# An attention and mixture-of-experts block: the bias of the attention's output projection, and who adds it

## The chip, the cores and the metric

The kernel runs on one core of a Trainium2 chip. The metric is the device time of one execution in microseconds, and less is better. Engines are named as follows: TensorE (PE in the rows), VectorE (DVE), ScalarE (ACT), GpSimd (POOL), and SyncE (SP), which here issues most of the DMAs.

## The reference

32 sequences of 512 tokens with 256 features pass through an attention layer and a feed-forward layer with experts, each with a layer norm ahead of it and one behind it:

```python
x = x + _layernorm(_L0_attn_ref(_layernorm(x), Wq, bq, Wk, bk, Wv, bv, Wo, bo))
x = x + _layernorm(_L0_ffn_ref(_layernorm(x), router_w, router_bias, sw1, sw3, sw2, ew1, ew2))
# in _L0_attn_ref: 16 heads of 16 features, rotary embedding, softmax, then
    out = jnp.einsum('bhqk,bkhd->bqhd', attn, v).reshape(B, L, D)
    return out @ Wo.T + bo
# in _L0_ffn_ref: a shared gated unit plus the two best of 8 experts for each token
```

The change concerns the last line of the attention, `out @ Wo.T + bo`, where `bo` is a row of 256 values that is the same for every token.

## The kernel before

**Numbers.** A matrix in fp32 is held as two fp16 halves, high and low, and a product is three fp16 products that accumulate in one bank of PSUM (`three`, L767 to L772). Weights are scaled by `WS` = 64, so whoever reads a bank also divides by 64.

**Items and turns.** The work is cut into items with short names, and each engine runs its items in the order of a list written out by hand, `ORDER` (L83 to L106). `program` (L280) unrolls a list over the turns of a software pipeline. In one turn the engines work on three sequences in different stages: the projections of the next one (stage a), the attention of the present one (stage b), and the output projection, norms, router and shared unit of the previous one (stage c). "-1" behind a word says that the item is issued one turn early, so a "-1" item at the end of a list stands directly ahead of the items at its start. "+1" says one turn late. An engine takes its items strictly in order, so an item that waits holds all the items behind it.

The names that matter here:

- `A0` to `A31` are score products (L827) whose row maxima VectorE takes (`maxima`, L1635). `C0` to `C31` are the transposed score products (L841) whose exponentials ScalarE takes (`exps`, L1097). A and C share two pairs of banks in turn: each use waits until the use before the last one has been read, so TensorE can be only two of them ahead. `W0` to `W15` weight the values with the exponentials (L854), and `OT0` to `OT3` turn the result into token order.
- `AT0`, `AT1` transpose the attention's output, and ScalarE and VectorE split it into `cT_h` and `cT_l`. `WO0` and `WO1` are the output projection, two tiles of 128 tokens each (`tokens`, L788). ScalarE empties their banks into `tok` (L1037).
- `LNO1` is the norm's statistics on VectorE (`norm_stats`, L1285), with the power -1/2 on GpSimd (L1163). `LNO2` is the norm's application on ScalarE (L996, four tiles), with GpSimd adding the residual tile by tile (L1181). `LNC1`, `LNC2` are the same for the norm ahead of the feed-forward layer, and `LNC1` waits for GpSimd's additions. `LNA1`, `LNA2` (L1533) belong to the norm ahead of the next sequence's attention.
- `XT0`, `XT1` transpose the result for the router (`RT`, whose items `GA` to `GD`, `POS` and, once in four turns, the tile table `TAB` are small VectorE steps). `XL` on GpSimd makes the low half that XT1 transposes. `Q0` to `Q3`, `V0`, `V1` are projections, `S0` to `S7` and `DS0`, `DS1` the shared unit.
- `E0` to `E15` are places into which the expert tiles are dealt, up to 18 items in a turn: `EX` (transposes), `EU` (up), `ED` (down). The first expert tiles appear at turn 5.
- `LNF1`, `LNF2` finish a sequence: norm and addition of the residual (GpSimd, L1190, `LNF2`), then the store by SyncE. `CL` (SyncE) loads the next sum, for which GpSimd's `GY0` waits, and `GY0` stands ahead of `XL`. `PF` (SyncE), once in four turns, issues eight padding DMAs.

**Banks.** Three banks of PSUM take the results of the other items in turn, in the order in which TensorE issues them. `claim` (L774) waits until the reader of the bank's last result is done.

**The bias.** At the start GpSimd clears a tile and makes a "pick" matrix with ones in rows 0 and 32 (L1153 to L1158), and VectorE puts the high and low halves of 64 times `bo` into rows 0 and 32 of `bias16` (L1461 to L1469). TensorE's first instruction waits for that (L972). Then, for each of the four token tiles of a sequence, the product of pick and bias16 opens the accumulation:

```python
if bias:
    mm(dst[:, u * D:(u + 1) * D], pick16[:, :], bias16[:, 2, :], start=True, stop=False)
```

## Time and profile before

| | |
|---|---|
| three runs | 3338.4, 3342.3 (median), 3344.4 us |
| the profiled execution | 3343.7 us, span 3341.8 us |
| TensorE busy | 2939.4 us, 88% |
| VectorE busy | 2630.6 us, 79% |
| ScalarE busy | 2333.7 us, 70% |
| GpSimd busy | 1930.8 us, 58% |
| mean granted TensorE clock | 0.959 of full speed |

Busy times are sums over the span. The first 173.5 us fill the pipeline, and what follows 3054 us is the tail with the last group of expert tiles; between them lie 31 turns of 86 to 98 us, which are told apart by the starts of ScalarE's readings of WO0. An idle time behind an instruction's row stands in brackets with what ended it. A granted clock of 1.00 is 2.4 GHz, one of 0.5 is 1.2 GHz.

### The profile page before, as it was taken

Reading aid. Unit: us, or ns where it says so; the run is one execution under the profiler, and the core shown is the slowest. Engines: PE = TensorE matmul, PEld = TensorE weight load, DVE = VectorE, ACT = ScalarE, POOL = GpSimd, SP = SyncE. Lnnn points to the kernel's source line nnn. Section 1 sums busy time; section 2 is a strip of 40 time slices with the busy share of each in tenths; the row PEclk is TensorE's granted clock in tenths of the full one; section 3 lists DMA queues with packets and bytes.
Section 4 is the critical chain, followed back from the end, with each engine's and each line's share of the span. In section 5 each row is a group of like instructions: output and inputs, shape, how many; then the busy total and the mean of one; then the engine's idle time right before and its main releaser. Section 6 shows DMA issues by size and latency. Waiting matters only on the chain.

```text
span 3341.8 us, 63162 instructions
## 1 busy us (share of the span) xinstructions
PE 2939.4 (88%) x21952; PEld 1439.1 (43%) x21952; DVE 2630.6 (79%) x5343; ACT 2333.7 (70%) x3058; POOL 1930.8 (58%) x2088
## 2 busy tenths in 40 slices
PE   3788888999999998999899999999999999998560
PEld 1223334454444444444444444444444444444450
DVE  6798898888888897889888897889878897773233
ACT  0455556887778877887778877887778777887351
POOL 4143344545556666666666667666566756656525
PEclk7899999999999999999999999999999999998795
DMA  3123224334446556455555556455555655445784
GB/s 106 33 80 107 68 70 137 107 108 128 127 119 164 141 143 181 138 130 153 154 144 143 155 149 174 124 144 147 152 153 139 165 149 148 125 146 149 232 269 161
DMA packets 225244, 464.79 MB, mean 139 GB/s; under 512 B 35488, under 2 KB 111136, under 8 KB 223904
## 3 DMA queue, kind: packets, MB, share of 16 engines
q1 hardware_dynamic: 180960, 386.13, 39.2%
q0 software_dynamic: 42240, 67.27, 9.2%
q10 hardware_dynamic: 1728, 7.35, 0.6%
q8 instruction: 177, 2.90, 0.4%
q14 instruction: 139, 1.14, 0.1%
HBM read 270.42 MB, written 155.66 MB: 127 GB/s over the span
## 4 chain that ended last, share of the span: by engine, by line
PE 52%; DVE 25%; issue 6%; POOL 6%; ACT 5%; DMA 3%; SPq 2%; DVEq 0%; POOLq 0%; ACTq 0%
PE psum L770 26%; PE psum L854 9%; DVE negm L1635 8%; PE psum L827 6%; PE psum L841 5%; PE psum L809 3%; POOL x L1181 2%; DVE xin L1533 2%; DVE st L1290 2%; PE psum L942 1%; DMA ys<-yt 1%; POOL rstd L1163 1%; ACT probs L1097 1%; DVE vaug L1516 1%; DVE rope L1558 1%
## 5 line engine op out<-in xcount | busy, mean ns | idle before, releaser
L1635 DVE TENSOR_REDUCE negm<-psum 128x2 f32<-128x1024 f32 x1024 | 1232.4, 1220 | 276.6 <-PE psum L827 262.3
L1097 ACT ACTIVATE probs<-psum 128x1024 f32<-128x1024 f32 x1024 | 1024.8, 1024 | 464.4 <-PE psum L841 458.3
L854 PE MATMUL psum<-probs,vaug 128*32 128x512 f32 x4096 | 550.5, 614 | 2.7 <-ACT probs L1097 2.6
L827 PE MATMUL psum<-kS,qS 48*128 48x512 f16 x2048 | 394.6, 392 | 80.5 <-DVE negm L1635 60.0
L841 PE MATMUL psum<-qS,kS 50*128 50x512 f16 x2048 | 374.0, 386 | 47.1 <-DVE negm L1635 34.3
L1237 POOL DMA_INDIRECT xs<-xr,slots x256 | 255.7, 999 | 170.9 <-DVE xr L1578 119.3
L1163 POOL TENSOR_TENSOR rstd<-veps,minus_half 128x4 f32<-128x4 f32 x128 | 133.4, 1042 | 355.1 <-DVE veps L1297 354.9
L1269 POOL DMA_INDIRECT shd<-ys,places x184 | 287.8, 1564 | 81.3 <-issue 43.4
L1203 POOL CAST eh_h<-gel 128x512 f16<-128x512 f32 x161 | 99.3, 617 | 368.3 <-ACT gel L1076 367.0
L827 PEld LDWEIGHTS psum<-kS,qS 48*128 48x128 f16 x2048 | 94.8, 93 | 450.9 <-DVE negm L1635 193.5
L770 PE MATMUL psum<-xT,wbuf 128*128 128x256 f16 x1932 | 245.3, 278 | 17.2 <-DVE mrows L1597 16.2
L1209 POOL TENSOR_TENSOR rope<-rope 128x512 f32<-128x512 f32 x128 | 177.8, 1389 | 124.3 <-DVE rope L1558 124.0
L841 PEld LDWEIGHTS psum<-qS,kS 50*128 50x128 f16 x2048 | 90.7, 93 | 338.1 <-issue 200.5
L770 PE MATMUL psum<-wbuf,eh_h 128*128 128x256 f16 x1288 | 221.8, 274 | 13.2 <-POOL eh_l L1205 8.8
L770 PEld LDWEIGHTS psum<-xT,wbuf 128*128 128x128 f16 x1932 | 180.5, 99 | 71.1 <-issue 49.2
L770 PE MATMUL psum<-cT_h,w_hi 128*128 128x512 f16 x512 | 197.6, 386 | 0.8 <-DVE hid L1545 0.7
L1558 DVE SCALAR_TENSOR_TENSOR rope<-psum,bqk_sb,tabs_sb 64x512 f32<-64x512 f32 x256 | 191.9, 750 | 3.7
L770 PE MATMUL psum<-cT_l,w_hi 128*128 128x512 f16 x512 | 194.8, 381 | 0.0
L770 PE MATMUL psum<-cT_h,w_lo 128*128 128x512 f16 x512 | 194.8, 380 | 0.0
L1205 POOL TENSOR_TENSOR eh_l<-gel,eh_h 128x512 f16<-128x512 f32 x161 | 186.0, 1156 | 13.1
L1069 ACT ACTIVATE xT<-psum 128x1024 f16<-128x1024 f16 x184 | 187.0, 1022 | 4.6 <-PE psum L942 2.9
L1076 ACT ACT_TABLE_LOAD x136 | 174.5, 1283 | 2.4
(213 smaller groups left out, 6207.8 us busy)
## 6 DMA issues: line engine op xcount, KB each, us to landing
wbuf<-wexp SPq DMA_DIRECT2D x161, 512.0 KB
ys<-yt SPq DMA_DIRECT2D x184, 256.0 KB, 2.9
xt<-xs SPq DMA_DIRECT2D x161, 257.0 KB
xs<-xs SPq DMA_DIRECT2D x64, 257.0 KB, 3.6
xin<-x_dram SPq DMA_DIRECT2D x32, 512.0 KB, 5.9
qS<-rot_h SPq DMA_DIRECT2D x256, 64.0 KB
kS<-rot_h SPq DMA_DIRECT2D x256, 64.0 KB
x<-x_dram SPq DMA_DIRECT2D x32, 512.0 KB, 7.9
```

What stands on the lines that cost most here:

```text
L770: last = mm(dst, a, b, start=(begin and k == 0), stop=(k == n - 1))
L827: last = mm(pair(("A", seq, n))[:, u * L:(u + 1) * L], qS[rows_of, unit, j, qt * P:(qt + 1) * P], kS[rows_of, unit, j, :], start=True, sto ...
L841: last = mm(pair(("C", s.n, m))[:, u * L:(u + 1) * L], kS[rows_of, unit, j, kt * P:(kt + 1) * P], qS[rows_of, unit, j, :], start=True, sto ...
L854: last = mm(pv[32 * j:32 * j + 32, :], vaug[:, s.n % 2, kt, 4 * g + j, :], probs[:, n % 2, j, :], start=(kt == 0), stop=(kt == 3))
L1069: A(xT[:, t % 2, :, :, :].rearrange("p a b c -> p (a b c)"), bank(s, item).bitcast(F16), ACT.Identity).then_inc(done(s, item), 1)
L1097: A(flat(probs[:, n % 2, 2 * p:2 * p + 2, :]), pair(("C", s.n, m)), ACT.Exp, scale=SM).then_inc(exp_done, 1)
L1205: TT(eh_l[:, t % 2, :], gel[:, t % 2, :], eh_h[:, t % 2, :], ALU.subtract).then_inc(eh_lo_made, 1)
L1209: TT(rope[:, n % 2, 0, :], rope[:, n % 2, 0, :], rope[:, n % 2, 1, :], ALU.add).then_inc(rope_sum, 1)
L1237: nc.gpsimd.indirect_dma_start(out=xs, out_offset=bass.IndirectOffsetOnAxis(ap=slots[:, c % 2, k * NT + t:k * NT + t + 1], axis=0), in_=xr ...
L1269: nc.gpsimd.indirect_dma_start(out=shd[:, n % 2, t, :], out_offset=None, in_=ys[g], in_offset=bass.IndirectOffsetOnAxis(ap=places[:, n, k ...
L1558: last = V.scalar_tensor_tensor(rope[to:to + P // 2, n % 2, 1, :], src[of:of + P // 2, :], bqk_sb[of:of + P // 2, b], tabs_sb[of:of + P // ...
L1635: V.tensor_reduce(negm[:, qt, :, j], pair(("A", seq, n)).rearrange("p (a b) -> p a b", b=L), axis=AX.X, op=ALU.max, negate=True).then_inc( ...
```

## The change

The bias product goes, with the tiles that it read, and so do the instructions that made them. ScalarE's two readings of the output projection's banks become two instructions of VectorE that scale the bank, add the bias row (fp32, broadcast over the tokens) and write `tok`. All five lists of `ORDER` are written anew; each holds the same items as before, but for `WO0` and `WO1`, which move from ScalarE's to VectorE's. The number of switches between ScalarE's two function tables that the lists ask for is the same in both, 139 each way.

```diff
 ORDER = {
     "SP": (
-        "CL LNC2 E0 REP0 E1 E2 E3 E4 E5 MT1 E6 LNF1 E7 XA1-1 XR-1 E8 DS1+1 E9 REP1 E10 E11 E12 MT0 E13 PF "
-        "LNF2 E14 E15").split(),
+        "CL LNC2 E0 LNF1 REP0 E1 E2 E3 XA1-1 XR-1 E4 E5 MT1 E6 E7 REP1 E8 E9 E10 E11 DS1+1 MT0 E12 PF E13 E14 "
+        "E15 LNF2").split(),
     "PE": (
-        "A27 V1 C6 C7 E0 C8 A28 XT0 XT1 W3 XA0-1 C9 RT C10 E1 A29 S0 XA1-1 C11 E2 W4 A30 E3 W5 C12 C13 RK E4 "
-        "A31 E5 W6 C14 C15 MT1 DS1+1 E6 A0 A1 E7 A2 W7 A3 S1 A4 C16 E8 A5 Q0-1 A6 C17 S2 C18 A7 S3 C19 E9 A8 "
-        "W8 A9 C20 W9 A10 Q1-1 A11 C21 S4 C22 C23 W10 OT0 C24 E10 C25 E11 W11 A12 S5 A13 C26 S6 A14 W12 OT1 "
-        "C27 A15 S7 C28 A16-1 Q2-1 C29 W13 C30 C31 E12 E13 A17-1 A18-1 MT0 W14 W15 OT2 A19-1 OT3-1 E14 A20-1 "
-        "AT0-1 AT1-1 A21-1 E15 C0-1 WO0-1 A22-1 WO1-1 C1-1 Q3-1 C2-1 C3-1 W0-1 A23-1 DS0 C4-1 W1-1 C5-1 A24-1 "
-        "V0-1 A25-1 A26-1 W2-1").split(),
+        "E0 A25 A26 W2 C7 XT0 C8 A27 W3 XT1 XA0-1 C9 A28 RT C10 E1 XA1-1 A29 C11 W4 E2 S0 A30 A31 E3 W5 C12 "
+        "C13 RK E4 E5 C14 A0 W6 DS1+1 E6 MT1 C15 A1 E7 A2 W7 A3 S1 A4 C16 E8 A5 Q0-1 A6 C17 S2 C18 S3 C19 A7 "
+        "E9 A8 A9 W8 C20 W9 A10 Q1-1 C21 A11 S4 C22 OT0 C23 W10 A12 C24 E10 W11 C25 A13 E11 S5 S6 A14 C26 W12 "
+        "OT1 A15 C27 S7 C28 A16-1 Q2-1 C29 C30 W13 E12 C31 A17-1 MT0 W14 A18-1 W15 OT2 A19-1 OT3-1 E13 A20-1 "
+        "AT0-1 AT1-1 E14 A21-1 C0-1 E15 WO0-1 WO1-1 C1-1 Q3-1 DS0 C2-1 A22-1 V0-1 A23-1 W0-1 C3-1 V1-1 C4-1 "
+        "C5-1 W1-1 C6-1 A24-1").split(),
     "ACT": (
-        "WO1 C1 C2 C3 LNO2 C4 DS0+1 C5 LNC2 C6 C7 E0 C8 XT0 XA0-1 C9 GX C10 E1 G0 XA1-1 S0 C11 E2 E3 C12 C13 "
-        "E4 E5 C14 C15 DS1+1 E6 E7 C16 E8 C17 G1 C18 S2 C19 E9 C20 C21 S4 C22 C23 C24 C25 E10 E11 G2 C26 S6 "
-        "C27 C28 C29 C30 C31 E12 E13 G3 LNF2 E14 AT0-1 AT1-1 E15 C0-1 WO0-1").split(),
+        "LNO2 C3 DS0+1 C4 C5 C6 LNC2 C7 E0 C8 XT0 C9 XA0-1 G0 GX C10 E1 XA1-1 C11 E2 S0 E3 C12 C13 E4 E5 C14 "
+        "DS1+1 E6 C15 E7 C16 G1 E8 C17 C18 C19 S2 E9 C20 C21 C22 C23 S4 C24 E10 G2 C25 E11 S6 C26 C27 C28 C29 "
+        "C30 C31 E12 G3 E13 AT0-1 AT1-1 E14 E15 LNF2 C0-1 C1-1 C2-1").split(),
     "POOL": (
-        "LNA1-1 LNO1 LNO2 LNC1 GY0 XL E0 GY1 RA2 E1 CU E2 RA3 GY2 E3 E4 RC2 E5 GY3 E6 E7 SC0 RC3 SH0 E8 RA0-1 "
-        "E9 SC1 E10 SH1 RC0-1 LNF1 RA1-1 SH2 SC2 E11 RC1-1 E12 E13 SH3 SC3 E14 LNF2 E15").split(),
+        "LNO2 LNA1-1 LNC1 E0 GY0 XL GY1 RC2 E1 CU E2 RA3 GY2 E3 E4 RC3 E5 GY3 E6 E7 RA0-1 E8 E9 SH0 SC0 RC0-1 "
+        "SH1 SC1 RA1-1 RC1-1 E10 E11 SH2 RA2-1 LNF1 SH3 E12 E13 SC2 SC3 E14 E15 LNF2 LNO1-1").split(),
     "DVE": (
-        "LNA1-1 A22 LNO1 Q3 A23 LNC1 A24 A25 A26 A27 V0 V1 LNA2-1 XT1 A28 RT XA0-1 E0 GA E1 GB GC E2 A29 S0 "
-        "A30 XA1-1 GD POS A31 MC1 TAB MT1 A0 A1 A2 GK0 A3 A4 E3 E4 S1 E5 A5 A6 Q0-1 A7 S2 A8 A9 S3 A10 E6 A11 "
-        "Q1-1 S4 OT0 E7 LNF1 A12 E8 A13 S5 A14 GK1 S6 E9 A15 MC0 A16-1 E10 E11 E12 OT1 E13 S7 Q2-1 A17-1 MT0 "
-        "A18-1 OT2 OT3-1 E14 A19-1 A20-1 AT0-1 AT1-1 A21-1 E15").split(),
+        "LNA1-1 WO0 WO1 LNO1 Q3 A22 A23 LNC1 V0 E0 V1 A24 A25 A26 LNA2-1 A27 XT1 A28 RT XA0-1 E1 GA GB GC A29 "
+        "XA1-1 A30 A31 S0 GD MC1 POS A0 TAB E2 MT1 A1 E3 GK0 A2 A3 E4 A4 S1 A5 A6 E5 Q0-1 A7 A8 A9 S2 A10 S3 "
+        "A11 E6 Q1-1 OT0 A12 S4 E7 LNF1 A13 S5 A14 S6 A15 OT1 GK1 A16-1 MC0 S7 Q2-1 MT0 A17-1 E8 E9 A18-1 OT2 "
+        "E10 E11 OT3-1 A19-1 A20-1 AT0-1 AT1-1 E12 E13 A21-1 E14 E15").split(),
 }
...
-        bias16 = sb("bias16", [P, 3, D], F16)
-        pick16 = sb("pick16", [P, P], F16)
...
-                    if bias:
-                        mm(dst[:, u * D:(u + 1) * D], pick16[:, :], bias16[:, 2, :], start=True, stop=False)
...
-            pe.wait_ge(c_made, 8)
+            pe.wait_ge(c_made, 3)
...
-                elif item[:2] == "WO":
-                    tp = int(item[2:])
-                    wait_filled(act, s, item)
-                    A(flat(tok[:, 2 * tp:2 * tp + 2, :]), bank(s, item), ACT.Identity, scale=1.0 / WS
-                      ).then_inc(done(s, item), 1)
...
-            nc.gpsimd.memset(bias16[:, 2, :], 0.0).then_inc(p_made, 1)
-            nc.gpsimd.memset(pick16[:, :], 0.0).then_inc(p_made, 1)
-            pool.wait_ge(p_made, 9)
-            nc.gpsimd.memset(pick16[0:1, :], 1.0).then_inc(p_made, 1)
-            pool.wait_ge(p_made, 10)
-            nc.gpsimd.memset(pick16[32:33, :], 1.0).then_inc(p_made, 1)
-            pool.wait_ge(p_made, 11)
...
-                V.tensor_scalar(rows_sb[:, D:2 * D], rows_sb[:, D:2 * D], WS, None, ALU.mult).then_inc(c_made, 1)
-                dve.wait_ge(c_made, 4)
-                V.tensor_copy(bias16[:, 0, :], bo_b).then_inc(c_made, 1)
-                dve.wait_ge(c_made, 5)
-                V.tensor_tensor(bias16[:, 1, :], bo_b, bias16[:, 0, :], ALU.subtract).then_inc(c_made, 1)
-                dve.wait_ge(c_made, 6)
-                dve.wait_ge(p_made, 10)
-                V.tensor_copy(bias16[0:1, 2, :], bias16[0:1, 0, :]).then_inc(c_made, 1)
-                V.tensor_copy(bias16[32:33, 2, :], bias16[32:33, 1, :]).then_inc(c_made, 1)
-                dve.wait_ge(c_made, 8)
+                dve.wait_ge(c_made, 3)
...
+                elif item[:2] == "WO":
+                    tp = int(item[2:])
+                    wait_filled(dve, s, item)
+                    if not s.first():
+                        dve.wait_ge(xr_lo, s.count(1, 0))
+                    V.scalar_tensor_tensor(tok[:, 2 * tp:2 * tp + 2, :],
+                                           bank(s, item).rearrange("p (t d) -> p t d", t=2), 1.0 / WS,
+                                           bo_b.unsqueeze(1).broadcast_to([P, 2, D]), ALU.mult, ALU.add
+                                           ).then_inc(done(s, item), 1)
```

## Rows read from the trace of the kernel before

**Rows 1.** Windows table of three turns. Columns: us, busy by engine, PEclk, DMA share, GB/s.

```profile
436.60:523.60 87.00, 74.30 (x505) 30.21 (x504) 80.30 (x176) 46.48 (x59) 36.50 (x44) 0.97 0.22 66
1460.40:1552.40 92.00, 90.14 (x696) 44.80 (x695) 79.81 (x161) 74.66 (x99) 63.10 (x67) 1.00 0.55 150
1647.20:1745.40 98.20, 89.51 (x668) 42.99 (x667) 75.94 (x153) 73.01 (x95) 60.98 (x65) 0.97 0.58 160
```

**Rows 2.** Waits of TensorE over one group of four turns, 1367.4 to 1745.4 us.

```profile
PE psum L874 <- POOL xr L1185: 5.9, 1, 5.9
PE psum L827 <- DVE negm L1635: 3.7, 8, 0.9
PE psum L770 <- DVE mrows L1597: 2.7, 1, 2.7
```

**Rows 3.** Windows table of two stretches of one turn, same columns as rows 1.

```profile
1461.67:1487.40 25.73, 24.45 (x205) 12.46 (x203) 24.78 (x65) 22.47 (x32) 17.58 (x22) 1.00 0.68 151
1487.40:1543.50 56.10, 55.53 (x406) 25.05 (x406) 45.42 (x76) 43.43 (x53) 36.21 (x38) 1.00 0.53 153
```

**Rows 4.** TensorE: the bias product (durations min/median/max), and timeline around WO1.

```profile
L798 PE MATMUL psum<-bias,pick x128: 269/273/421, 171.8 to 3053.0; 128*128 128x256 f16 x128
1458.91 0.39 PE L827 MATMUL psum<-kS,qS 48*128 48x512 f16 x2
1459.23 0.28 PE L798 MATMUL psum<-bias,pick 128*128 128x256 f16 x1
1460.01 0.27 PE L798 MATMUL psum<-bias,pick 128*128 128x256 f16 x1
1460.87 0.39 PE L841 MATMUL psum<-qS,kS 50*128 50x512 f16 x2
```

**Rows 5.** ScalarE's and VectorE's bank reads by line, durations min/median/max in ns.

```profile
L1037 ACT ACTIVATE tok<-psum x64: 588/597/598, 173.5 to 3054.0; 128x512 f32<-128x512 f32 x64
L1516 DVE SCALAR_TENSOR_TENSOR vaug<-psum,rows_sb x128: 410/412/425, 51.1 to 2898.0; 128x256 f32<-128x256 f32 x128
L1539 DVE SCALAR_TENSOR_TENSOR hid<-hid,psum x128: 673/677/690, 199.8 to 3102.6; 128x512 f32<-128x512 f32 x128
```

**Rows 6.** VectorE's timeline in one turn: start us, us, instruction, [idle before].

```profile
1461.67 1.41 DVE L1290 BATCH_NORM_STATS2 st<-tok 128x6 f32<-128x256 f32 x4 [0.22 <-ACT tok L1037]
1465.99 1.23 DVE L1635 TENSOR_REDUCE negm<-psum 128x2 f32<-128x1024 f32 x1
1468.73 0.43 DVE L1290 BATCH_NORM_STATS2 st<-x 128x6 f32<-128x256 f32 x1 [0.26 <-POOL x L1181]
1469.76 4.61 DVE L1635 TENSOR_REDUCE negm<-psum 128x2 f32<-128x1024 f32 x4
```

**Rows 7.** Costliest groups of the page, ScalarE's exponentials.

```profile
L1097 ACT ACTIVATE probs<-psum 128x1024 f32<-128x1024 f32 x1024 | 1024.8, 1024 | 464.4 <-PE psum L841 458.3
```

**Rows 8.** Timeline of ScalarE and GpSimd in the same turn.

```profile
1465.16 2.08 ACT L996 ACTIVATE tok<-tok,shift,rstd 128x256 f32<-128x256 f32 x4 [0.20 <-POOL shift L1165]
1465.90 2.79 POOL L1181 TENSOR_TENSOR x<-x,tok 128x256 f32<-128x256 f32 x4 [0.78 <-ACT tok L996]
```

**Rows 9.** TensorE's timeline at the score product A30 of the same turn.

```profile
1487.44 0.39 PE L827 MATMUL psum<-kS,qS 48*128 48x512 f16 x2 [0.92 <-DVE negm L1635]
```

**Rows 10.** One VectorE line of the norms (min/median/max ns), and GpSimd's residual add.

```profile
L1296 DVE SCALAR_TENSOR_TENSOR negmean<-mv,cst x128: 162/164/1132, 13.7 to 3331.1; 128x4 f32<-128x4 f32 x128
1642.91 2.36 POOL L1190 TENSOR_TENSOR shd<-shd,x1d 128x1024 f32<-128x1024 f32 x1
```

**Rows 11.** Timeline at the start of GpSimd, VectorE and TensorE.

```profile
15.79 0.31 POOL L1153 MEMSET bias<- 128x256 f16 x1
16.84 1.02 POOL L1163 TENSOR_TENSOR rstd<-veps,minus_half 128x4 f32<-128x4 f32 x1
20.10 0.29 DVE L1461 TENSOR_SCALAR rows_sb<-rows_sb 128x256 f32<-128x256 f32 x1
21.73 1.97 PE L809 MATMUL psum<-ident,xin 128*128 128x128 f32 x8 [21.73 <-DVE bias L1469]
```

More of the change, by code:

```diff
@@ L786, in features, with tokens @@
                              xh[:, kt, :], xl[:, kt, :]) for kt in range(kts)]).then_inc(sig, 1)
-            def tokens(s, item, tp, w0, kts, xh, xl, bias=False):
+            def tokens(s, item, tp, w0, kts, xh, xl):
                 if s.first():
                     pe.wait_ge(w_lo_made, NCH)
-                if s.first() and bias:
-                    pe.wait_ge(p_made, 11)
                 dst, sig = claim(s, item)
@@ L801, in tokens @@
                                    w_hi[:, w0 + k * D:w0 + (k + 1) * D], w_lo[:, w0 + k * D:w0 + (k + 1) * D])
-                                  for k in range(kts)], not bias)
+                                  for k in range(kts)])
                 last.then_inc(sig, 1)
@@ L888, in item_pe @@
                         wait_emptied(pe, s, f"AT{kt}")
-                    tokens(s, item, int(item[2:]), WO0, KT, cT_h, cT_l, bias=True)
+                    tokens(s, item, int(item[2:]), WO0, KT, cT_h, cT_l)
                 elif item[:2] == "DS":
```

## The prediction

> **What bounds the kernel now.** I read the windows first, turn by turn, because busy shares over the whole span mix stages. In a plain turn TensorE is busy 90.1 of 92.0 us, VectorE 79.8 [rows 1]. So TensorE sets the pace almost everywhere, and it has 1.9 us a turn to win. Two other kinds of turn stand beside it. In the five before the expert tiles TensorE is busy 74.3 of 87.0 us and VectorE 80.3: there VectorE is nearer to being the bound [rows 1]. And once in four turns TensorE waits 5.9 us for the second transpose, which the padding DMAs delay through CL and GY0, and the turn takes 98.2 us [rows 1, 2].
>
> Then I asked where in a plain turn TensorE's idle time lies. The windows of two stretches of the same turn show it. Call T the start of LNO1's statistics, 1461.67. From T to the release of A30 (25.7 us) VectorE is busy 24.8 us and TensorE 24.5. In the 56 us behind it TensorE is busy 55.5 and VectorE only 45.4 [rows 3]. The one long wait of the turn, 0.92 us, ends the first stretch: TensorE issues A30 when VectorE has the maxima of A29 [rows 9]. **The first stretch belongs to VectorE, the rest to TensorE.** What counts is in which of them each piece of work falls.
>
> **The change, part by part.** The sum is made against the profiled execution, 3343.7 us; it is 1.4 above the median of 3342.3.
>
> *The bias product.* Seven products take 1460.01 - 1459.23 = 0.78 us, 0.11 each [rows 4]; its duration of 0.27 us overlaps its neighbours. Four a sequence make 0.44 us, and 128 make 14.3 us. They lie behind A30 and ahead of the next T, so a plain turn gets them back in full.
>
> *The readings of the bank.* ScalarE gives up two of 0.60 us. The nearest rows for VectorE's new instruction are 0.41 us for half the elements, with a bank and a bias row as here, and 0.68 us for 512 elements from a bank [rows 5]. I take 0.65 us each, 1.3 a turn; the bounds are 0.6 and 0.8. WO0's reading can run while TensorE makes WO1; WO1's takes the place of ScalarE's, which ended just ahead of T: T comes 0.8 us behind the last product of WO1 [rows 4, 6] before and after.
>
> *A22.* VectorE did its maxima ahead of LNO1, in the time in which it now reads WO0 and WO1; only 0.22 us of idle time stood there [rows 6]. The new list puts A22 behind LNO1 and Q3, on both engines. So 1.15 us of VectorE (a quarter of 4.61) [rows 6] enters the stretch that VectorE bounds, and 0.32 us of TensorE (1458.91 to 1459.23) [rows 4] leaves the stretch that TensorE bounds. VectorE reached A23 at T + 4.3 and LNC1 at T + 5.5 [rows 6]; it will reach LNC1 at T + 6.6.
>
> *LNO2, the step that I think decides.* ScalarE applied the norm from T + 3.5, and GpSimd's four additions ended at T + 7.0 [rows 8]; LNC1's last statistic, which waited for the fourth, ended at T + 7.5 [rows 6]. Now ScalarE has C2 ahead of LNO2, and TensorE issues C2 behind DS0. By TensorE's rates: WO1 ends at T - 0.8, C1 takes 0.3, Q3 1.3 (six products of twice the columns), DS0 2.7 (24 of 0.11), C2 0.3; that is T + 3.8. Its exponential takes 1.02 us [rows 7], so LNO2 starts near T + 5.0, 1.5 later. The additions end at T + 8.5, and LNC1's last statistic at T + 9.05. VectorE arrives at T + 6.6, so it stands idle for about 0.9 us where it had 0.4. The end of LNC1 moves by 1.55 us, which holds the 1.15 of A22 already. What VectorE has between LNC1 and A29's maxima is the same in both lists. A30 is released at T + 27.3 in place of T + 25.8.
>
> *A plain turn:* + 1.55 ahead of A30, - 0.44 - 0.32 behind it, **+ 0.8 us**. Lower bound: the additions keep their time (+ 1.15 less the 0.4 idle, less 0.76), 0.0. Upper bound: LNC2 now waits behind C6, so ScalarE's exponential of GX may come up to 0.6 late, + 1.4.
>
> *The first five turns.* VectorE bounds more than one stretch, so the savings of TensorE need not pay: + 1.6 each, 0.8 over a plain turn, bounds 0 and 2.8.
>
> *The turn with the tile table and the one behind it.* TAB stood ahead of MT1 and cost 2.7 us of TensorE [rows 2]. In the new lists ED and DS1 are issued ahead of MT1, but A1's maxima stand behind TAB, and A3 waits for them; VectorE has the same work from T to C16. Its short idle pieces, 0.9 us, are used up: + 0.6 for + 1.55, and then - 0.76. In the next turn the stall at XT1 is set by SyncE and not by VectorE: the padding DMAs come about 0.5 earlier (MT0 ahead of A18 and of one more expert item, but ED ahead of PF), and W3 stands ahead of the stall where A28 did, 0.7 us more work inside the wait. With - 0.76 behind A30 again the pair gives **- 1.3 us**, bounds - 4 and + 1.5. LNF1 and XA1, XR come earlier on SyncE; nothing waits for them in the trace, so they cost nothing. If SyncE reached them before their buffers were free, the expert tiles' loads behind them would be late.
>
> *The start.* GpSimd's memsets from 15.79 to 16.84 stood directly ahead of the first norm's power, and VectorE's five instructions from 20.10 on directly ahead of TensorE's first product at 21.73 [rows 11]. Both go: - 1.0 and - 1.5, together **- 2.5 us**; nothing if the weights' load is late next, which bounds it from below.
>
> *Sum.* 20 plain turns at + 0.8 are 16; the first five add 4 to their share; 6 pairs at - 1.3 are - 8; the start is - 2.5. That is + 9.5, or 3353.2, and 3352 against the median.
>
> **A rule of the skill.** VectorE's small step `negmean` takes 0.164 us as a median and up to 1.13 [rows 10], so something holds it at times. The Trainium skill, page "SBUF — State Buffer", section "Who interferes with whom", says that a VectorE instruction with two SBUF inputs contends with a GpSimd instruction that reads SBUF, and one with at most one such input does not. The new reading has one SBUF input, like the line with 410 to 425 ns in every one of 128 cases [rows 5]; the rule and the row agree that it will not stretch.
>
> **The rivals.** *Faster: TensorE sets the pace everywhere.* If C2's exponential is earlier than I work out, or VectorE has room in the first stretch, a plain turn gets its 0.44 us, and the new lists may also take out waits. For it: 98% busy TensorE [rows 1]. Against it: VectorE's 24.8 of 25.7 us [rows 3]. It decides from the point at which A30 is no longer released by VectorE. Price: - 14.3 - 2.5, so 3326; with half of the 1.9 us of idle time in 20 turns and a few of TAB's waits it goes to 3305. Chance 0.30.
>
> *No change.* The two sides cancel: 0 to + 0.4 in a plain turn, 3335.7 to 3349, around 3343. Chance 0.22.
>
> *Slower by more: the residual add of the last sum collides with LNO1.* GpSimd's and ScalarE's LNF2 now stand behind E15. ScalarE's part ends near T - 0.7, and GpSimd's 2.36 us [rows 10] then ends near T + 1.65, while LNO1's `negmean` comes at T + 1.9. If it is a little later, negmean waits for up to 1.13 - 0.16 = 0.97 us in each of some 26 turns, on the same path: + 25, so 3377. By the same rule of the Trainium skill, same page and section, negmean (two SBUF inputs) would wait for the add, which reads SBUF. Chance 0.07.
>
> *The lists do it, not the bias.* The edit to the bias might be worth nothing and the new order everything. That is no other time, but another cause; two kernels would show it, each with one of them.
>
> **How the numbers follow.** My forecast is 3352 us, with a chance of 0.41. A measurement of this kernel tells about 0.2%, 6.7 us, from no change. Forecast and collision lie mostly above that, though the forecast's lower bounds reach under it: slower 0.46, same 0.23, faster 0.31. The range is 3323 to 3372: it takes in the first rival's price and the upper bound of a plain turn, and leaves out its lower end and the collision. The forecast's own range is 3340 to 3370.
>
> **What would show each step right or wrong.** The line of bias and pick is gone, and WO1's last product is 0.44 us nearer to WO0's first. The readings of `tok` from the bank take 0.6 to 0.8 us on VectorE. LNO2's first tile starts about 5.0 us behind T, with C2's exponential ahead of it, and the additions are what LNC1 waits for. TensorE's wait at A30 grows from 0.9 to above 2 us. The wait at XT1 in one of four turns stays near 6. I am wrong if the wait at A30 is no longer than before, or if plain turns come out below 92 us.

## The result, and the profile after

The kernel after takes 3325.0 us (median of five runs, 3320.7 to 3328.5), the kernel before 3344.4 beside it (3338.4 to 3349.1). The ratio is 0.9937, with a 95% interval of 0.9924 to 0.995: **0.6% faster, where 0.3% slower was forecast.** The profiled execution of after took 3327.7 us, its span 3325.8; that of before 3343.7 and 3341.8. The sections below divide up the 16.0 us between the two spans.

The busy times of the page come first, then the share of each engine in the chain of work that ended last. Both are of the kernel after.

```profile
PE 2921.5 (88%) x21824; PEld 1425.0 (43%) x21824; DVE 2619.5 (79%) x5402; ACT 2303.9 (69%) x2994; POOL 1928.2 (58%) x2084
...
PE 63%; DVE 14%; ACT 7%; issue 6%; DMA 4%; POOL 3%; SPq 3%; ACTq 0%; POOLq 0%; DVEq 0%
```

TensorE is busy 18 us less and has 128 products fewer. VectorE is busy 11 us less although it reads 64 banks more: other steps of it have become shorter. The windows of after answer to [rows 1] and [rows 3]; the columns are the same. The lines are: a turn of the first five, the plain turn from T = 1463.93, its stretches up to A30 and from there on, and the two turns that follow, with the tile table and with the stall at XT1.

```profile
435.86:527.57 91.71, 76.21 (x500) 29.38 (x498) 80.90 (x170) 45.41 (x58) 36.71 (x44) 0.93 0.21 68
1463.93:1555.54 91.61, 88.88 (x692) 43.95 (x690) 77.81 (x162) 73.61 (x96) 62.93 (x68) 1.00 0.58 151
1463.93:1490.56 26.63, 24.52 (x208) 12.31 (x206) 24.57 (x66) 23.75 (x33) 20.47 (x21) 1.00 0.59 153
1490.56:1555.54 64.98, 64.36 (x485) 31.64 (x486) 53.24 (x97) 49.85 (x64) 42.46 (x48) 1.00 0.57 150
1555.54:1649.61 94.07, 88.74 (x684) 43.66 (x682) 84.89 (x181) 73.11 (x95) 62.20 (x67) 1.00 0.56 140
1649.61:1747.26 97.65, 90.84 (x670) 43.59 (x668) 79.54 (x162) 72.25 (x93) 62.34 (x67) 0.95 0.60 160
```

A30 is released at T + 26.63 (before: T + 25.8) and the rest of the turn takes 64.98 us (before: 66.3, to T = 1553.71). From one start of LNO1's statistics to the next, the lengths divide the difference of the spans:

```
                                      before    after
ahead of the first T                   176.2    174.8
first five turns                       444.3    445.2
turns 5 to 8, four                     369.2    377.9
ten plain turns behind them, each      92.05    91.74
five pairs (tile table, then XT1)      194.9    190.9
the last two turns                     170.3    169.4
the tail                               287.2    286.7
```

The turns of before go from 80 us (the last) to 99, not from 86 to 98 as told ahead of the prediction. The gain is in the pairs, 3.9 us each. Plain turns give 0.3, and four turns became 8.7 us *longer*. TensorE's waits in one group of four turns, 1372.66 to 1747.26 us, answer to [rows 2]: us in total, times, longest.

```profile
PE psum L868 <- POOL xr L1166: 4.1, 1, 4.1
PE psum L821 <- ACT probs L1086: 4.1, 9, 0.5
PE psum L821 <- DVE negm L1616: 2.4, 7, 1.4
PE psum L803 <- DVE xin L1514: 2.4, 3, 0.8
```

The wait for `mrows` is gone and the one at XT1 is 1.8 shorter. Two waits came in their place: for ScalarE's exponentials, and of the transposes XA0 for VectorE's LNA2 (`xin`). The rest of what answers to before: VectorE's reading of the bank [rows 5]; LNO2 on ScalarE and the additions on GpSimd [rows 8]; LNC1's last statistic [rows 6]; A30 [rows 9]; and the first product [rows 11].

```profile
L1484 DVE SCALAR_TENSOR_TENSOR tok<-psum,rows_sb x64: 674/688/693, 173.4 to 3038.4; 128x512 f32<-128x512 f32 x64
...
1468.73 2.06 ACT L990 ACTIVATE tok<-tok,shift,rstd 128x256 f32<-128x256 f32 x4
1469.46 2.78 POOL L1162 TENSOR_TENSOR x<-x,tok 128x256 f32<-128x256 f32 x4 [1.99 <-ACT tok L990]
1472.28 0.43 DVE L1271 BATCH_NORM_STATS2 st<-x 128x6 f32<-128x256 f32 x1 [0.26 <-POOL x L1162]
1490.56 0.39 PE L821 MATMUL psum<-kS,qS 48*128 48x512 f16 x2 [0.18 <-DVE negm L1616]
...
19.22 1.97 PE L803 MATMUL psum<-ident,xin 128*128 128x128 f32 x8 [19.22 <-DVE bqk_sb L1441]
```

**TensorE's time in three parts.** Busy time alone does not say why it is shorter, since products take longer at the lower clock. From TensorE's instructions and the clock records of each trace I took, for the 29 turns from the first T: the stalls (idle pieces of over 0.1 us before an instruction); half of the occupied time for which the granted clock is 0.5, that is 1.2 in place of 2.4 GHz; and what is left, the *net work*.

```
us, 29 turns        before   after          per group of four, from turn 9 on
stalls               155.7   159.0   +3.3   17.0 -> 16.5
low clock             33.1    61.2  +28.1    3.4 ->  5.6
net work            2517.9  2473.2  -44.7  358.3 -> 352.0
```

The sum is -13.3, and the start, the last two turns and the tail bring another -2.8. So in these turns the new lists and the missing products take 45 us off TensorE's work, and the lower clock takes 28 of them back.

**VectorE between LNC1 and A30.** The same steps take less time here than before, and that bears on A30. These are the small gate steps ahead of A29's maxima in the plain turn, first before, then after:

```profile
1481.38 0.95 DVE L1311 TENSOR_TENSOR gss<-gexp,cst 128x32 f32<-128x32 f32 x1
1484.27 0.71 DVE L1335 TENSOR_TENSOR gone<-cst,gidf 128x32 f32<-128x32 f32 x2
1485.02 1.11 DVE L1340 TENSOR_TENSOR gmask<-gone 128x32 f16<-128x32 f32 x1
```

```profile
1485.96 0.46 DVE L1292 TENSOR_TENSOR gss<-gexp,cst 128x32 f32<-128x32 f32 x1
1488.37 0.29 DVE L1316 TENSOR_TENSOR gone<-cst,gidf 128x32 f32<-128x32 f32 x2
1488.69 0.55 DVE L1321 TENSOR_TENSOR gmask<-gone 128x32 f16<-128x32 f32 x1
```

They take 1.5 us less in all. GpSimd's `eh_l` (1.16 us) stood beside `gmask` before; now it starts at 1489.28, behind `gmask`. VectorE has two idle pieces there that it did not have, 0.53 and 0.51 us, in which it waits for score products. So LNC1's last statistic ends 1.3 us later behind T than before, and A30 comes 0.85 later.

### The profile page after: what moved, and what is told of

Its sections match the earlier page's. It is cut to its first block, busy times and chain, and to the rows that moved or that the text cites. A ratio compares the mean times of both kernels' runs of the same rounds, so it can differ in the third digit from the quotient of the medians.

```text
span 3325.8 us, 62934 instructions
## 1 busy us (share of the span) xinstructions
PE 2921.5 (88%) x21824; PEld 1425.0 (43%) x21824; DVE 2619.5 (79%) x5402; ACT 2303.9 (69%) x2994; POOL 1928.2 (58%) x2084
## 4 chain that ended last, share of the span: by engine, by line
PE 63%; DVE 14%; ACT 7%; issue 6%; DMA 4%; POOL 3%; SPq 3%; ACTq 0%; POOLq 0%; DVEq 0%
PE psum L768 34%; PE psum L848 10%; PE psum L821 7%; PE psum L835 7%; DVE negm L1616 6%; ACT probs L1086 4%; PE psum L803 3%; DVE xin L1514 2%; PE psum L936 2%; DMA ys<-yt 1%; DMA shd<-shs 1%; SPq L729 1%; SPq L728 1%; DMA xs<-xs 1%; DVE rope L1539 1%
## 5 line engine op out<-in xcount | busy, mean ns | idle before, releaser
L848 PE MATMUL psum<-probs,vaug 128*32 128x512 f32 x4096 | 559.4, 617 | 0.1
L1190 POOL TENSOR_TENSOR rope<-rope 128x512 f32<-128x512 f32 x128 | 164.6, 1286 | 593.3 <-DVE rope L1539 592.6
L835 PE MATMUL psum<-qS,kS 50*128 50x512 f16 x2048 | 391.2, 392 | 45.0 <-DVE negm L1616 24.5
L1075 ACT ACTIVATE yt<-psum,xt 128x256 f32<-128x256 f32 x322 | 134.8, 471 | 69.6 <-PE psum L768 66.8
```

What stands on the lines that cost most here:

```text
L835: last = mm(pair(("C", s.n, m))[:, u * L:(u + 1) * L], kS[rows_of, unit, j, kt * P:(kt + 1) * P], qS[rows_of, unit, j, :], start=True, sto ...
L848: last = mm(pv[32 * j:32 * j + 32, :], vaug[:, s.n % 2, kt, 4 * g + j, :], probs[:, n % 2, j, :], start=(kt == 0), stop=(kt == 3))
L1190: TT(rope[:, n % 2, 0, :], rope[:, n % 2, 0, :], rope[:, n % 2, 1, :], ALU.add).then_inc(rope_sum, 1)
```

## The experiments

Each kernel was timed beside the kernel before; ratios are to it, with 95% intervals. To compare with the kernel after, read them against its 0.9937. A "group" is the mean of the five groups of four turns from turn 9 on (turns are counted from 0).

**The parts of the change, each alone.** First the new lists with the old bias: the bias products and ScalarE's readings stay, WO0 and WO1 stand behind C0 in ScalarE's list.

```diff
- ... LNF2 C0-1 C1-1 C2-1
+ ... LNF2 C0-1 WO0-1 WO1-1 C1-1 C2-1
```

> The five new lists with the bias as it was before: the four bias products a sequence and ScalarE's two readings stay, so WO0 and WO1 go from VectorE's list to ScalarE's, behind C0. Theory L (the lists bring the gain, because TensorE's list changes between kinds of product 2869 times where it did 3118 times, at about 0.1 us each, some 24 us, of which new waits eat a part): this kernel keeps most of the gain over the kernel before, -8 to -16 us, ratio 0.995 to 0.998. Theory B (the bias product brings it: 128 times 0.11 us and 2.5 us at the start): no gain, ratio 0.999 to 1.002.

Measured: 3368.1 us, 1.0065 (1.005 to 1.008). The net work of a group is 354.9, the stalls 20.8, and a new wait is at the head of the list of 1400 to 2700 us:

```profile
PE psum L770 <- ACT tok L1037: 14.8, 13, 1.2
```

Then the old lists with the new bias; VectorE's list begins with LNA1, WO0, A22, WO1, LNO1.

```diff
- LNA1-1 A22 LNO1
+ LNA1-1 WO0 A22 WO1 LNO1
```

> The old five lists with the new bias: no bias product, VectorE reads the banks, WO0 ahead of A22 and WO1 behind it in VectorE's list. Theory L: the bias alone brings little, since VectorE sets the pace in the first stretch of a turn and now has 1.3 us more there; the 14.3 us of TensorE's time come back elsewhere; together -6 to +10 us, ratio 0.998 to 1.003. Theory B: the whole gain, ratio 0.993 to 0.996. My forecast's own reasoning (VectorE bounds the stretch from LNO1 to A30) asks for a wait at A30 above 2 us in this one, where before it was 0.9.

Measured: 3365.6, 1.0055 (1.0041 to 1.007). Plain turns take 93.1 us. The wait at A30 is not above 2 us, and the stretch up to it is no longer: in the turn from T = 1474.35 A30 starts at T + 25.8, as before. TensorE's C1, behind the last product of WO1, and A30:

```profile
1472.12 0.39 PE L835 MATMUL psum<-qS,kS 50*128 50x512 f16 x2
...
1500.12 0.39 PE L821 MATMUL psum<-kS,qS 48*128 48x512 f16 x2 [0.92 <-DVE negm L1616]
```

What is longer lies ahead of T: it comes 2.2 us behind the start of C1, where it came 0.8 behind [rows 4, 6]. With the 0.44 us of products gone, that is nearly all of the 1.1 us. Each half alone is some 20 us *slower* than before, and the two together 19 faster. Neither "the bias" nor "the lists" is the cause by itself. As the waits tell it, the new order has a place on VectorE for WO's readings, and it is short only when ScalarE is out of the path from WO to LNO1.

Third, the kernel before with the four bias products left out and the bias added nowhere (its output lacks that bias).

```diff
- tokens(s, item, int(item[2:]), WO0, KT, cT_h, cT_l, bias=True)
+ tokens(s, item, int(item[2:]), WO0, KT, cT_h, cT_l)
```

> The kernel before with the bias product left out and nothing put in its place: the output projection's bias is not added at all. ScalarE still reads the banks, and the constants are still made. It prices the 128 products alone. If TensorE's time is paid back in full: -14 us, ratio 0.9957. If the stretch that VectorE bounds swallows it: the products lie outside that stretch, so I still expect -10 to -14. Only if VectorE or ScalarE set the pace at WO would it be under -5.

Measured: 3341.1 where 3348.4 stood beside it, 0.9984 (0.9972 to 0.9995): 5 us, not 14. A group has 1.5 less net work and 1.3 more stalls; the three waits at XT1 between 1400 and 2700 us grow to 20.4 us, up to 7.5 each. The difference from here to the old lists with the new bias, 24 us, is what VectorE's readings cost where nothing else is moved. So **more VectorE work in the part that VectorE bounds does lengthen the turn, in the old lists, but it does so ahead of T and not at A30, where my forecast had it.**

**LNO2's place.** The kernel after, with LNO2 ahead of C2's exponential again.

```diff
- LNO2 C3 ... C0-1 C1-1 C2-1
+ LNO2 C2 C3 ... C0-1 C1-1
```

> The changed kernel with one edit to ScalarE's list: LNO2 ahead of C2's exponential, not behind it. The trace of the changed kernel has LNO2 4.9 us behind the start of LNO1's statistics, and 3.5 before. If this delay costs time in each turn, as the prediction's deciding step says, LNO2 starts at 3.5 us again and the kernel gets 0.3 to 0.9 us a turn faster than the changed one: 10 to 25 us, ratio to the kernel before 0.986 to 0.991. If the delay is covered (VectorE waits for score products there anyway): within 3 us of the changed kernel, ratio 0.993 to 0.995, or slower by a few us where C2's exponential is late for A22.

Measured: 3367.6, 1.0061 (1.0044 to 1.0077), 41 us slower than after. TensorE now waits for the late exponential, with this line over 1400 to 2700 us where the kernel after has 12.7 us:

```profile
PE psum L821 <- ACT probs L1086: 31.4, 42, 2.0
```

LNO2 starts at T + 3.6 here. But TensorE stands 1.1 us for the exponential in a plain turn, VectorE's idle time ahead of LNC1 grows from 0.5 to 1.5 us, and LNC1's last statistic ends at T + 9.6, not 8.8. The step that I feared costs less than the one it makes room for. Next, C2 ahead of DS0 on TensorE, so that both come sooner:

```diff
- Q3-1 DS0 C2-1 A22-1
+ Q3-1 C2-1 DS0 A22-1
```

> The kernel after, but TensorE's score step C2 stands ahead of DS0, so C2's exponentials run earlier on ScalarE and LNO2 behind them too, at the price of 58 more changes of kind. Theory (LNO2's place behind C2 costs little as long as C2's exponential isn't late; kinds cost 0.1 us): +6 us against the kernel after. Rival (the late LNO2 is what still bounds the turn between the projection and A30): plain turns shorter by 0.5 us or more, -10 us or better against the kernel after.

Measured: 3348.9, 1.0006 (0.9997 to 1.0015), 23 us slower than after. Net work of a group is 353.4 (+ 1.3 for 8 changes of kind more), stalls 19.1 (+ 2.6). LNO2 starts at T + 3.6, but now TensorE waits 1.1 us at C2 for an exponential, and LNC1's last statistic ends at T + 9.75. So neither kernel has LNO2 early and everything else in time; what its lateness alone costs is not shown.

**Changes of kind.** TensorE's list mixes four kinds of product: scores, probabilities by values, float32 transposes, and all others. In the list of after a product is followed by one of another kind 2869 times, before 3118 times. In a group, as the traces have it, there are 380 such changes where there were 416, 36 fewer. First, two pairs of neighbours taken apart:

```diff
- RK E4 E5 C14 A0
+ RK E4 C14 E5 A0
- S5 S6 A14 C26
+ S5 A14 S6 C26
```

> The kernel after, but TensorE's list has two pairs of neighbouring score steps taken apart, so that TensorE changes between kinds of products 113 times more (2982 against 2869); nothing else differs. Theory (a change of kind costs TensorE about 0.1 us, and this is a part of what the change gave): about 113 x 0.1 = +11 us against the kernel after, so a ratio to the kernel before near 0.9970, and the occupied time of a group of four turns +1.8 us. Rival (the order within the list is free, the gain is the bias and the stalls alone): within 3 us of the kernel after.

Measured: 3348.5, 1.0007 (0.9997 to 1.0017), + 23 us. The net work of a group is 353.9, + 1.9 for 16 changes: 0.12 us each, about as expected. The other half of a group's + 3 are stalls (18.1), which the theory did not have. Next, moved together:

```diff
- A6 C17 S2 C18 S3 C19 A7 ... A10 Q1-1 C21 A11 S4 C22 OT0
+ A6 C17 S2 S3 C18 C19 A7 ... A10 Q1-1 S4 C21 A11 C22 OT0
```

> The kernel after, but TensorE's list has score steps and feed-forward steps of each kind moved together at two places, 121 changes of kind fewer (2748). Theory (0.1 us a change): -12 us against the kernel after, about 3313 us, if no step that is moved comes late for its reader. Rival (changes of kind are free, or a stall takes the place): 0 to +8 us against the kernel after, with longer waits of TensorE for ScalarE's exponentials or for VectorE.

Measured: 3403.6, 1.0166 (1.0153 to 1.0179), the slowest of all: stalls of 25.8 in a group, for exponentials and hidden rows that came late. Net work did not fall (352.7). The same in the kernel before:

```diff
- RK E4 A31 E5 W6
+ A31 RK E4 E5 W6
```

> The kernel before, but TensorE's score step A31 stands beside C13, so TensorE changes 58 times less between kinds of products (3060 against 3118). Theory (about 0.13 us a change, as when pairs were taken apart in the kernel after): the occupied time of a group of four turns, with the clock's loss taken off, 0.9 us less than the 358.2 of before, and the time -7 us, 3339 us beside 3346, if no new wait comes. Rival (changes of kind are free): the occupied time stays at 358.2 within 0.3 us.

Measured: 3361.7, 1.0049 (1.0034 to 1.0064). Net work falls by 0.6 for 8 changes, stalls rise by 2.6. So a change costs 0.08 to 0.16 us in three of four kernels. In the fourth, with 16 changes fewer, no saving shows; waits shorter than my bound of 0.1 us may hide it, which is not shown. At 0.12 the 36 fewer changes are an estimated 4.3 of the 6.3 us of net work of a group, and the sixteen missing products' 1.8 most of the rest. The parts alone gave less: the new lists 3.4 (358.3 to 354.9), the missing products 1.5. In each of these kernels the stalls weighed more.

**The tile table.** MT1 ahead of DS1 and E6 again, as before:

```diff
- A0 W6 DS1+1 E6 MT1 C15
+ A0 W6 MT1 DS1+1 E6 C15
```

> The kernel after, but the maxima transpose MT1 stands ahead of DS1 and E6 in TensorE's list again, as in the kernel before. Theory (this one move took away the wait of 2.7 us for mrows, and with it most of the 2 to 3 us that a turn with a table block has gained): that wait comes back in 8 turns, 8 x 2.0 to 2.7 = +16 to +22 us against the kernel after, the turn with the table block 96.5 instead of 94.5 us. Rival (the wait went because VectorE has the maxima ready sooner): no wait, within 3 us of the kernel after.

Measured: 3341.9, 0.9994 (0.9984 to 1.0003), + 19 us: in the expected band. The wait is back, in the list of 1400 to 2700 us:

```profile
PE psum L768 <- DVE mrows L1578: 9.0, 3, 3.0
```

A pair takes 193.2 us, so this one move holds 2.3 of the 3.9 us that the change gains in each.

**GpSimd beside VectorE's gate steps.** RA2, RC2 and RC3 where the list of before had them:

```diff
- LNO2 LNA1-1 LNC1 E0 GY0 XL GY1 RC2 E1 ... GY2 E3 E4 RC3 E5 ... SH2 RA2-1 LNF1
+ LNO2 LNA1-1 LNC1 E0 GY0 XL GY1 RA2 E1 ... GY2 E3 E4 RC2 E5 ... RC3 RA0-1 ... SH2 LNF1
```

> The kernel after, but GpSimd's list has RA2, RC2 and RC3 where the kernel before had them, so GpSimd works on the rope tiles while VectorE does the small gate steps. Theory (GpSimd's work beside VectorE's small two-input steps holds those up, 1.4 us a turn, and the list of after took that away; but TensorE does not wait for them): the gate steps gss, gone, gmask take 0.95, 0.71, 0.55 us again instead of 0.46, 0.29 and 0.55, and the time is +0 to +8 us against the kernel after. Rival (that contention is a main part of the gain): +25 us or more.

Measured: 3327.1, 0.9943 (0.9928 to 0.9957), the same as after. The rows of `gss`, in order before, after and this kernel, from 1000 to 2700 us (busy us, mean ns), show that my expectation had the step wrong, since the steps became shorter still:

```profile
L1311 DVE TENSOR_TENSOR gss<-gexp,cst 128x32 f32<-128x32 f32 x18 | 14.1, 784 | 0.2
```

```profile
L1292 DVE TENSOR_TENSOR gss<-gexp,cst 128x32 f32<-128x32 f32 x18 | 10.0, 554 | 0.0
```

```profile
L1292 DVE TENSOR_TENSOR gss<-gexp,cst 128x32 f32<-128x32 f32 x19 | 4.1, 215 | 0.0
```

So putting RA2, RC2 and RC3 back does not bring the long gate steps back, and making the steps shorter still brings nothing. It does not follow that their 1.5 us from before to after brought nothing; the kernels with LNA2 moved, further down, bear on that.

**What the kernel after gives back.** Which stall stands ahead of each drop of the clock? Before, in turns 5 to 28, every drop comes with the stall for `mrows` or at XT1, and turns 5 to 8 have one in all. After, they have four, one in each turn, and ahead of each stands XA0 waiting for LNA2. TensorE's timeline in turn 7 of after, and the windows around it:

```profile
828.28 0.66 PE L803 MATMUL psum<-ident,xin 128*128 128x128 f32 x4 [1.90 <-DVE xin L1514]
```

```profile
828.00:831.00 3.00, 2.31 (x26) 1.18 (x26) 3.00 (x4) 1.70 (x3) 0.00 (x0) 0.93 0.94 227
831.00:834.00 3.00, 3.00 (x16) 2.28 (x15) 2.78 (x23) 2.85 (x5) 0.00 (x0) 0.50 0.76 129
```

TensorE is busy all through the second window and does 16 instructions in it at 1.2 GHz. First I put XA0 later on TensorE:

```diff
- XT1 XA0-1 C9 A28 RT C10
+ XT1 C9 A28 XA0-1 RT C10
```

> The kernel after, but TensorE's transposes XA0 stand behind C9 and A28 instead of ahead of them (one change of kind more). In the kernel after they wait for VectorE's LNA2 (1.90 us in turns 5 to 8, 0.8 us in most later ones), and behind seven of ten drops of the granted clock in turns 5 to 24 stands that wait. Theory (the wait and the drops that follow it are what the kernel after gives back of its gain): the wait goes, turns 5 to 9 take 366 us instead of 377.9, the clock's loss there is 2 us instead of 10, the later groups 372 instead of 374.5: -20 us against the kernel after, about 3305 us, ratio near 0.988. Rival (the drops follow from a denser TensorE, whatever stalls it, or LNA2's product is on the path anyway and the wait moves to the next step): within 5 us of the kernel after.

Measured: 3332.4, 0.9957 (0.9943 to 0.9971), + 7 us: the theory fell. XA0 no longer waits, A28 does, for VectorE (2.73 us in turns 5 to 8, 1.6 later), and the clock falls behind that instead: low clock 8.4 in a group, not 5.6. One place further:

```diff
- XT1 XA0-1 C9 A28 RT C10
+ XT1 C9 A28 RT XA0-1 C10
```

> The kernel after, but XA0 stands behind C9, A28 and the router product RT. Theory (as for XA0 behind A28, one step more of slack): within 3 us of that kernel, faster than the kernel after by about 20 us. Rival (XA0's reader on VectorE or XA1 behind it is then late): a new wait of TensorE near XA1, slower than the kernel with XA0 behind A28 by over 5 us.

Measured: 3343.6, 0.9992 (0.9982 to 1.0003), + 18. So the lateness is VectorE's. Its and GpSimd's timelines in the same turn of after say why:

```profile
823.92 4.30 DVE L1514 SCALAR_TENSOR_TENSOR xin<-xin,mv,rstd 128x256 f32<-128x256 f32 x4
828.15 1.21 DVE L1616 TENSOR_REDUCE negm<-psum 128x2 f32<-128x1024 f32 x1
```

```profile
823.45 2.06 POOL L1166 TENSOR_TENSOR xr<-tok,xr 128x1024 f16<-128x1024 f32 x1 [4.02 <-ACT xr L998]
825.45 0.81 POOL L1197 CAST rot_h<-rope 128x512 f16<-128x512 f32 x1
826.34 1.21 POOL L1199 TENSOR_TENSOR rot_l<-rope,rot_h 128x512 f16<-128x512 f32 x1
```

LNA2's four products take 4.30 us; one takes 0.47 where nothing is beside it. The first takes 1.87 and ends just behind GpSimd's `xr`, the second 0.83 beside the cast, the third 1.37 beside `rot_l`. In before the four took 3.4 us in these turns and began at T + 13.9; here they begin at T + 15.0 to 15.3. So they end some 2.1 us later behind T, and more than half of that is the later start. In the groups from turn 9 on, where only `xr` overlaps, they take 3.2. I moved LNA2 out of the way of `xr`:

```diff
- V0 E0 V1 A24 A25 A26 LNA2-1 A27
+ V0 E0 V1 A24 LNA2-1 A25 A26 A27
```

> The kernel after, but VectorE's four LNA2 products stand behind A24 instead of behind A26. In the kernel after the first of the four takes 2.0 us (1.87 in turns 5 to 8, where the third takes 1.37 too) and the others 0.47; it ends 0.3 us after GpSimd's sum xr beside it. Behind A24 it would run about 2.9 us sooner, ahead of that sum. Theory (GpSimd's two-input sums hold LNA2, LNA2 makes XA0 late, and the drops of the clock follow): LNA2 takes 1.9 us instead of 3.2 and 4.3, the waits at XA0 go, the clock's loss in turns 5 to 9 is 2 us instead of 10; -20 to -30 us against the kernel after. Rival (A25 and A26 are late instead, and TensorE waits for them): the waits move to A27 or A28, within 8 us of the kernel after.

Measured: 3327.5, 0.9945 (0.9928 to 0.9961). The four products take 1.66 us, and turns 5 to 8 take 367.9 us in place of 377.9 with no time at the low clock. But from turn 9 on TensorE waits for maxima instead (40.8 us between 1400 and 2700 us, up to 1.5 each, where after has 10.9); stalls are 20.8 in a group, and the gain is lost again. Theory and rival each hold in one part of the kernel. The longest of these waits is at A30. In the plain turn from T = 1455.10 two of VectorE's gate steps stand beside GpSimd's large ones again, the three take 2.7 us as in the kernel before, and A30 is released at T + 27.8:

```profile
1476.89 0.90 DVE L1292 TENSOR_TENSOR gss<-gexp,cst 128x32 f32<-128x32 f32 x1
1480.46 1.10 DVE L1321 TENSOR_TENSOR gmask<-gone 128x32 f16<-128x32 f32 x1
```

```profile
1476.58 1.16 POOL L1199 TENSOR_TENSOR rot_l<-rope,rot_h 128x512 f16<-128x512 f32 x1
1480.36 1.15 POOL L1186 TENSOR_TENSOR eh_l<-gel,eh_h 128x512 f16<-128x512 f32 x1
```

```profile
1482.88 0.60 PE L821 MATMUL psum<-kS,qS 48*128 48x512 f16 x4 [1.51 <-DVE negm L1616]
```

That is the late A30 of my forecast: in this kernel the gate steps are on the path. The control, one place later and again beside `xr`:

```diff
- V0 E0 V1 A24 A25 A26 LNA2-1 A27
+ V0 E0 V1 A24 A25 LNA2-1 A26 A27
```

> The kernel after, but LNA2 stands between A25 and A26, half way to the kernel with LNA2 behind A24: still beside GpSimd's sum xr. Theory (the overlap is what counts): LNA2 takes as long as in the kernel after or nearly so (3 us and more), its first or second product 1.8 us or more, A26 is late by that; no gain, 0 to +15 us against the kernel after. Rival (only the place ahead of XA0 counts): as fast as with LNA2 behind A24.

Measured: 3389.0, 1.0124 (1.0108 to 1.0141), + 62 us, far outside my band. LNA2 in turn 7, and GpSimd beside it:

```profile
826.44 3.82 DVE L1514 SCALAR_TENSOR_TENSOR xin<-xin,mv,rstd 128x256 f32<-128x256 f32 x4
```

```profile
827.10 2.14 POOL L1166 TENSOR_TENSOR xr<-tok,xr 128x1024 f16<-128x1024 f32 x1 [4.02 <-ACT xr L998]
```

One place in a list is the difference between 1.66 and 3.82 us, and now it stands in front of A26: TensorE's waits for maxima grow to 50.8 us between 1400 and 2700 us, up to 3.5 each. The last kernel has LNA2 right behind LNC1:

```diff
- LNC1 V0 E0 V1 A24 A25 A26 LNA2-1 A27
+ LNC1 LNA2-1 V0 E0 V1 A24 A25 A26 A27
```

> The kernel after, but LNA2 stands right behind LNC1, ahead of V0, E0 and V1. Theory: clear of xr too, but beside GpSimd's power steps of 1.0 us (rstd) that follow LNC1, so between 1.9 and 3 us; V0, E0 and V1's reads are 2 us late, and TensorE's next users of their banks may wait. Between -25 and +10 us against the kernel after. Rival (GpSimd's small steps hold it just as xr does): LNA2 3 us or more, +10 us or worse.

Measured: **3313.1 us, 0.9899 (0.9882 to 0.9915)**, faster than both. LNA2 in turn 7, GpSimd beside it, and the window of turns 5 to 8 of this kernel:

```profile
804.82 1.67 DVE L1514 SCALAR_TENSOR_TENSOR xin<-xin,mv,rstd 128x256 f32<-128x256 f32 x4
```

```profile
804.75 1.01 POOL L1144 TENSOR_TENSOR rstd<-veps,minus_half 128x4 f32<-128x4 f32 x1
...
810.07 2.06 POOL L1166 TENSOR_TENSOR xr<-tok,xr 128x1024 f16<-128x1024 f32 x1 [3.92 <-ACT xr L998]
```

```profile
612.88:980.05 367.17, 351.92 (x2730) 173.59 (x2729) 305.19 (x623) 284.34 (x361) 185.87 (x222) 1.00 0.43 126
```

The same window of after reads:

```profile
620.04:997.90 377.86, 361.01 (x2730) 177.45 (x2729) 313.17 (x623) 285.03 (x361) 186.03 (x222) 0.97 0.41 122
```

The same count of products, 8 us less VectorE time, 9 us less TensorE time, 10.7 us less in all. The start and the first five turns give 7 more; from turn 9 on a group takes 375.6 us, 1.2 more than after, which takes 6 back. There the gate steps take 2.7 us again, and A30 waits 1.5 us.

## Why the prediction was wrong

*The plain turn: the sign failed, and both of its terms were wrong.* I had + 0.8; it is - 0.3. Both of my own signs of being wrong came true: the wait at A30 is shorter than before, and plain turns take less than 92 us. The times up to LNC1 came out: LNO2 starts at T + 4.8 (I had 5.0), LNC1's last statistic ends at T + 8.8 (9.05), VectorE's reading takes 0.69 us (0.65).

**The first failed step is "+ 1.55 ahead of A30", with the sentence that what VectorE has between LNC1 and A29's maxima is the same in both lists.** A30 came 0.85 us later and waits 0.18 us, not more than 2. LNC1 was late by 1.3 us, but behind it the three gate steps took 1.3 us where they had taken 2.8, a gain of which VectorE lost 1.0 again in waiting for score products. The items are the same and their durations are not. In the two kernels with LNA2 moved in which the gate steps take 2.7 us, A30 waits 1.5 us and comes at T + 27.2 to 27.8; I had 27.3. No kernel changes the gate steps alone; that GpSimd's work beside them sets their length is read from the timelines.

**The second failed step is "- 0.44 - 0.32 behind it": I priced TensorE's new list by what was taken out of it, as if its order were free.** Behind A30 the turn gives back 1.3 us. The runs show 6.3 us less net work in a group, where the sixteen products are 1.8; 3.4 come with the new lists alone. That fewer changes of kind are the reason, about 4.3, rests on three kernels of four: the one with pairs moved together does not agree.

*"A plain turn gets them back in full"* failed by itself too: without the products, and with nothing else changed, 14 us of TensorE bring 5.

*The pair: mis-sized.* I had - 1.3 with bounds of - 4 and + 1.5; it is - 3.9 on average. I let TAB's 2.7 us mostly stay. The kernel with MT1 moved back shows that DS1 and E6 ahead of MT1 take that wait away, 2.3 us of the pair. The stall at XT1 went to 4.1 and did not stay near 6.

*The count.* Twenty plain turns and six pairs are 32 turns, one more than there are: 0.8 us too many in the sum.

*The first five turns: mis-sized.* I had + 1.6 each, + 8; it is + 0.9 in all. Not because VectorE isn't near to the bound there: net work fell by 7.0, and the low clock took 8.8.

*Turns 5 to 8: left out.* I had these at the plain turn's + 0.8, and the pair's; they are + 8.7, the one place where after is much slower. Moving LNA2 shows where it comes from: with LNA2 sooner and clear of `xr` the wait at XA0 and the drops of the clock are gone, and the four turns take 367.9 us. How much of it is GpSimd's hold and how much the later start was not taken apart.

*The start: mis-sized.* The first product comes at 19.2, 2.5 us sooner, as worked out, but only 1.4 are left at the first T: the next wait, for the weights' low half, grows from 12.4 to 14.1 us. That was my bound.

*The rule of the Trainium skill.* By the Trainium skill, page "SBUF — State Buffer", section "Who interferes with whom", a VectorE instruction with two SBUF inputs contends with a GpSimd instruction that reads SBUF. I weighed it for the new reading of the bank, where the trace agrees that nothing stretches (674 to 693 ns in 64 cases). I never asked it of the steps that the lists move. LNA2 has two SBUF inputs, and the trace agrees there as well: 0.47 us alone, 1.87 beside `xr`. The gate steps `gss` and `gmask` are of the same sort.

*The rivals.* "TensorE sets the pace everywhere", 3326 us, is within 1 us of the time, but by luck and not for its reason: it counted 14.3 us of products and no clock. The time lies in the range that I gave only because that rival's price did. The residual add did not collide (`negmean` takes 0.20 us at 1465.79). "The lists do it" is refuted as it stood: the lists alone are 20 us slower.

**Still open.** Why net work did not fall with the pairs moved together, and why the new order loses 28 us to the clock where the stalls are nearly the same in sum. In turns 5 to 28 the clock falls 10 times before and 15 times after, and 10 of the 15 stand behind XA0's wait for LNA2; the first five turns, with 8.8 of the 28 us, were not taken apart.

## What to carry to other kernels

When a list of instructions is written anew, cost the new order and not only the edit beside it: ask of each moved step what runs beside it on the other engine, and what it now stands in front of. Steps that only stand between two moved ones change their duration too: here the gate steps, by 1.5 us. Divide the bounding engine's time into stalls, time at the low clock and net work before explaining a difference; here the three moved by + 3, + 28 and - 45 us, and the 29 turns by 13. And a half of a change that is slower alone doesn't show that the half is bad: two halves of + 20 us made - 19 together.

## What the runs showed of the hardware

- **GpSimd holds a VectorE step with two SBUF inputs nearly until its own instruction ends**, when that is a large one: 1.87 us in place of 0.47 beside a 2.06 us sum. Beside GpSimd's 1.01 us power step on 128x4 elements the same four products were not held (1.67 us in all). By the rule of the Trainium skill (page "SBUF — State Buffer", section "Who interferes with whom") both pairs contend. The first case agrees; in the second the rows show no stretch.
- **A stall may cost more behind it than in it.** 1.90 us of waiting at XA0 in each of turns 5 to 8 was followed each time by a stretch at 1.2 GHz, 10 us in four turns. But in the kernel with RA2 moved back the same four waits (6.7 us, up to 1.7) were followed by none; its turns 5 to 8 take 372.0 us:

```profile
PE psum L803 <- DVE xin L1514: 6.7, 4, 1.7
```

```profile
618.40:990.40 372.00, 353.25 (x2731) 173.78 (x2729) 313.23 (x624) 284.50 (x361) 185.88 (x223) 1.00 0.43 123
```

- **Going from one kind of product to another seems to cost TensorE about 0.12 us**, as far as the net work tells (0.08 to 0.16 in three kernels; a fourth, with 16 fewer in a group, showed no saving) on top of the products.
